# All groups' edge records loaded in the last batches of the message stage, instead of group by group in the first layer

## What was changed

SP loads the records of all groups in the last seven batches of the message stage, 19 groups a batch (`REC_STEP`), behind the edge types of two batches on. DVE then makes all of `drel_tab` in one instruction of 128x262 elements ahead of pass 0. The load of the records and the 128x2 subtraction per group are gone from pass 0. `rec_tab`, `drel_tab`, `ew16` and `node_id` are allocated outside the space that the message stage's tiles share with later ones.

```diff
+        REC_STEP = -(-NG // (NMB - REC_AT - 2))
...
-        rec_in = [sem(f"rec_in{i}") for i in range(RING)]
+        rec_in = sem("rec_in")
...
-        drel_done = PerGroup("drel_done", (0,))
...
                     sp.dma_start(dst_row[0, 0:E].rearrange("(p c) -> p c", p=EP), typf[:, :]).then_inc(rec_out, 16)
+                    sp.wait_ge(pads_out, 48)
+                    sp.wait_ge(e0_ready, 1)
+                    sp.wait_ge(rec_out, 32)
+                for g in range((b - REC_AT - 2) * REC_STEP, min((b - REC_AT - 1) * REC_STEP, NG)):
+                    if g >= 0:
+                        e0 = sp.value_load(e0_row[0:1, g:g + 1], min_val=0, max_val=E)
+                        sp.dma_start(rec_tab[:, g, :, :].rearrange("p k f -> p (k f)"),
+                                     rec[bass.ds(e0, GE), :].rearrange("(p k) f -> p (k f)", k=K)).then_inc(rec_in, 16)
             for q in range(2):
                 sp.wait_ge(msg_out[q], 16 * ((NMB - q + 1) // 2))
-            sp.wait_ge(rec_out, 32)
-            sp.wait_ge(pads_out, 48)
-            sp.wait_ge(e0_ready, 1)
...
-                    if p == 0:
-                        sp.dma_start(rec_tab[:, cut(g, 1), :, :].rearrange("p a k f -> p (a k f)"),
-                                     rec[bass.ds(e0, GE), :].rearrange("(p k) f -> p (k f)", k=K)).then_inc(rec_in[u], 16)
...
+            dve.wait_ge(rec_in, 16 * NG)
+            link(nc.vector.tensor_tensor(out=drel_tab[:, :, :], in0=rec_tab[:, :, :, 1].bitcast(f32),
+                                         in1=group_base[:, :].unsqueeze(2).to_broadcast((P, NG, K)), op=ALU.subtract))
...
-            def drel_of(g, u, n):
-
-                dve.wait_ge(rec_in[u], rec_count(0, u, n))
-                rel = rec_tab[:, cut(g, 1), :, 1].bitcast(f32).rearrange("p a k -> p (a k)")
-                nc.vector.tensor_scalar(col(drel_tab, g), rel, group_base[:, cut(g, 1)],
-                                        None, ALU.subtract).then_inc(drel_done.sem, 1)
...
-                    if p == 0:
-                        dve.wait_ge(drel_done.sem, drel_done.at(0, g))
...
-                            (9, outer.offset), (4, inner.variance), (8, outer.variance), (0, drel_of)])
+                            (9, outer.offset), (4, inner.variance), (8, outer.variance)])
```

More of the change, by code:

```diff
@@ L138, in gnn_kernel @@
         val, tot, rows_s, rows_d = (walk_rows[:, q, :] for q in range(4))
+        rec_tab = sb("rec_tab", [P, NG, K, 4], i32)
+        drel_tab = sb("drel_tab", [P, NG, K])
+        ew16 = sb("ew16", [P, 4, K, PARTS + 1], bf16)
+        node_id = sb("node_id", [P, NG, J])
         stage_ctx = ctx.enter_context(ExitStack())
@@ L169, in gnn_kernel @@
         xb = sb("xb", [P, RING, J, D])
-        rec_tab = sb("rec_tab", [P, NG, K, 4], i32)
         G = sb("G", [P, RING, K, D])
@@ L186, in gnn_kernel @@
         hx = sb("hx", [P, 4, J, D])
-        drel_tab = sb("drel_tab", [P, NG, K])
         ew_tab = sb("ew_tab", [P, NG, K])
@@ L197, in gnn_kernel @@
         th = sb("th", [P, 4, K])
-        ew16 = sb("ew16", [P, 4, K, PARTS + 1], bf16)
         ew_rest = sb("ew_rest", [P, 4, K])
         dst_bc = sb("dst_bc", [P, RING, GE])
-        node_id = sb("node_id", [P, NG, J])
         deg_tab = sb("deg_tab", [P, NG, J, 2])
@@ L395, in gnn_kernel @@
         FREE = {0: (base_done, H_done), 1: (sum_done,), 2: (xd_done,), 3: (sT_done, o_done), 4: (sum_done,), 5: (agg_done,), 6: (agg_done,)}
-        def rec_count(p, u, n):
-            return n * 16 + 16
         def G_count(p, u, n):
```

## The program it belongs to

```python
# layer 0: typed messages, then two norms
out = x @ w_self.T + b_self + segment_sum(xr[edge_type, src] + relation_bias[edge_type], dst)
x = layernorm(x + (norm(out) * ln_gamma + ln_beta))
# layer 1
x = layernorm(x + relu((x + segment_sum(x[src], dst)) @ W + b))
# layer 2: edge weight from an MLP, then a normalised convolution
ew = sigmoid(gelu(concat(x[src], x[dst]) @ mlp_w1 + mlp_b1) @ mlp_w2 + mlp_b2)
x = layernorm(x + segment_sum((x @ conv_w)[src] * dinv[src] * ew * dinv[dst], dst) + self_loops + conv_b)
# layer 3: two rounds with a weight from edge_attr and the question
for _ in range(2):
    h = 0.5 * h + 0.5 * segment_sum(h[src] * edge_sim, dst) / deg
x = layernorm(x + h)
```

## Where the time went without the edit

| what | before |
|---|---|
| median of 3 runs (lowest to highest) | 3403.65 us (3401.23 to 3405.53) |
| the profiled execution's own time | 3401.79 us |
| its span | 3400.0 us, 69514 instructions |
| busy over the span: PE, DVE, POOL, ACT | 2897.8 (85%), 2387.3 (70%), 1940.7 (57%), 1620.2 us (48%) |
| busy in the 100 us from 800 on (pass 0): DVE, PE, POOL, ACT | 100.00, 76.46, 73.27, 73.59 us |
| busy in the 75 us from 500 on (last message batches): PE, DVE | 72.31, 35.74 us |

### Its profile

The page is one execution under the profiler, slowest core; times in us unless marked ns, Lnnn a source line. Parts: engine busy times, 40 slices in busy tenths (PEclk is TensorE's granted clock), DMA queues, the critical chain, the costliest instruction groups (busy, mean ns, idle before and its releaser), DMA issues.

```text
span 3400.0 us, 69514 instructions
## 1 busy us (share of the span) xinstructions
PE 2897.8 (85%) x20825; PEld 2449.6 (72%) x20825; DVE 2387.3 (70%) x9607; ACT 1620.2 (48%) x4536; POOL 1940.7 (57%) x1949
## 2 busy tenths in 40 slices
PE   6999998877777799998999961139999788879999
PEld 5889997766666577776777751127777688879999
DVE  7977774999999677776655565557777533337776
ACT  0011110677777555554444435558888511125555
POOL 4455531677777666655555510026666477767776
PEclk9999998899999899999999985569999899999999
DMA  2234422444444455555554538875555577768887
GB/s 68 59 106 110 111 73 62 123 130 132 131 129 126 130 174 170 172 170 148 137 136 137 136 89 291 290 232 177 170 171 171 155 208 197 214 203 271 270 271 223
DMA packets 428935, 550.24 MB, mean 162 GB/s; under 512 B 82120, under 2 KB 401195, under 8 KB 428542
## 3 DMA queue, kind: packets, MB, share of 16 engines
q1 hardware_dynamic: 297989, 356.74, 35.6%
q0 software_dynamic: 48192, 98.79, 11.1%
q10 hardware_dynamic: 82361, 89.98, 7.5%
HBM read 377.40 MB, written 167.87 MB: 160 GB/s over the span
## 4 chain that ended last, share of the span: by engine, by line
PE 51%; DMA 5%; issue 3%; SPq 3%; POOL 3%; DVE 1%; ACT 1%; ACTq 0%; POOLq 0%; DVEq 0%
PE bank L1394 10%; PE bank L1379 7%; PE bank L1465 6%; PE bank L1400 5%; PE bank L1373 4%; PE bank L1444 3%; PE bank L1526 3%; POOL G L767 3%; PE bank L1377 3%; PE bank L1473 2%; DMA G<-x,rec_tab 2%; PE bank L1482 2%; PE bank L1474 2%; DMA xa<-x 2%; SPq L609 1%
## 5 line engine op out<-in xcount | busy, mean ns | idle before, releaser
L767 POOL DMA_INDIRECT G<-x,rec_tab x786 | 755.1, 961 | 464.8 <-issue 166.9
L767 POOL DMA_INDIRECT G<-x2s,rec_tab x262 | 253.8, 969 | 423.6 <-SPq L642 289.1
L1315 PE MATMUL bank<-w_rel,xm 128*128 128x128 f32 x3920 | 493.6, 281 | 0.0
L1379 PE MATMUL bank<-G,S 128*128 128x128 f32 x3144 | 484.4, 277 | 0.0
L1315 PEld LDWEIGHTS bank<-w_rel,xm 128*128 128x128 f32 x3920 | 456.2, 193 | 13.2
L1187 DVE TENSOR_SCALAR sT<-dst_bc,node_id 128x256 f32<-128x256 f32 (+1 forms) x786 | 232.2, 351 | 288.9 <-PE bank L1465 173.3
L1379 PEld LDWEIGHTS bank<-G,S 128*128 128x128 f32 x3144 | 419.5, 194 | 0.0
L1394 PE MATMUL bank<-S,G 128*128 128x384 f32 x1048 | 385.4, 491 | 31.1 <-DMA xa<-x 21.4
L1123 DVE TENSOR_SCALAR S<-node_iota,drel_tab,simw_tab 128x384 f32<-128x384 f32 x524 | 228.7, 480 | 230.5 <-PE bank L1379 230.1
L1373 PE MATMUL bank<-xa,half_ident 128*128 128x128 f32 x1572 | 312.5, 281 | 75.0 <-DMA G<-x,rec_tab 49.2
L1123 DVE TENSOR_SCALAR S<-node_iota,drel_tab 128x384 f32<-128x384 f32 (+1 forms) x786 | 374.2, 517 | 0.6 <-issue 0.5
(11 more groups left out here) (196 smaller groups left out, 5916.3 us busy)
## 6 DMA issues: line engine op xcount, KB each, us to landing
xa<-x SPq DMA_DIRECT2D x655, 192.0 KB
x<-o SPq DMA_DIRECT2D x393, 192.0 KB
dst_bc<-dst_row SPq DMA_DIRECT2D x262, 128.0 KB
x2s<-o ACTq DMA_DIRECT2D x131, 192.0 KB
h<-o ACTq DMA_DIRECT2D x131, 192.0 KB
xa<-h SPq DMA_DIRECT2D x131, 192.0 KB
xb<-x SPq DMA_DIRECT2D x131, 192.0 KB
xa<-in_x_dram SPq DMA_DIRECT2D x130, 192.0 KB
```

What stands on the lines that cost most here:

```text
L767: pool.indirect_dma_start(G[:, u, k, :], None, ps["gather"], bass.IndirectOffsetOnAxis(ap=rec_tab[:, g, k, 0:1], axis=0)).then_inc(G_in[u] ...
L1315: ins = nc.tensor.matmul(to, xm[:, b % 2, r_, c * MC:(c + 1) * MC], w_rel[:, r_ * D:(r_ + 1) * D], start=False, stop=(r_ == R - 1))
L1379: ins = nc.tensor.matmul(bj(u % 4)[:, j, :], S[:, u, k, j, :], G[:, u, k, :], start=False, stop=(k == K - 1))
```

## A guess before measuring

The prediction took DVE to bound pass 0 and PE the last message batches, with SP falling behind there: 3403.65 + 58 (later x load) - 26 (subtraction gone) = 3435 us, 8 in 10 between 3398 and 3458.

## Timing with the edit

Change in run time: +2.1%.

The changed kernel takes 3475.38 us (median of 4 runs, 3472.0 to 3477.68), the kernel before 3403.11 us: ratio 1.0211, 95% interval 1.0198 to 1.0224. The profiled execution took 3477.68 us, its span is 3475.9 us.

The account below looks back on a forecast made before the run.

Parts of the forecast that it names:

- The direction and the cause of the loss: Last message batches: 19 record loads take SP 20.7 us against a 10.85 us batch, so SP falls behind; slower 0.82.
- Its size: Start of pass 0: SP's 131 loads at 1.09 us each move the first x load from 580.52 to about 639, 58 us later.
- hidden as forecast: Message stage: edge types come late for the last three batches, hidden because the last batch ends before SP finishes at 638 us.
- The step that failed: Pass 0 on DVE: removing the subtraction gives back an estimated 0.2 us a group, 131 x 0.2 = 26 us less.
- The other side: Pass 0: other stretched DVE instructions wait less too, giving back 83 us against 58, so 3379 us; chance of faster 0.11.
- the false credit: Pass 0: the 26 us taken off the sum for the removed subtraction, 0.2 us for each of 131 groups.

## Review

### Why the prediction was wrong

**The direction and the cause of the loss were right.** The prediction took SyncE's sequencer as what holds the kernel once 19 record loads stand in each of the last message batches, since that is about twice what a batch lasts. That is the main cause of the 72 us. Of SyncE's time 131 loads at 1.14 us each take about 150 us, the seven batches meant to hold them last 76 us, and the first load of x in pass 0, which stands behind them, is issued at 650.33 us and no longer at 580.52. With the move of the loads alone, and the subtraction left as it was, the kernel took 3472.03 us against 3475.38 for the whole change and 3403 before. With the same number of loads at fixed rows, which leaves out the read of each group's offset and with it which records belong to a group, it took 3400.61 us. With only eight loads a batch moved, and the other 75 groups' loads and all subtractions left in pass 0, it took 3401.79 us.

**Its size was too small.** The prediction put that load of x at 639 us, 58 us later; it came 70 us later. The loads with the edge types between them took 150.9 us (494.63 to 645.53) where the prediction had 144.8, since a load costs 1.14 us and not 1.09. Between the last record load and the first load of x SyncE needs 4.8 us of its own, for which the prediction had 1. And the first block began 1.2 us late. The edge types came late for four batches, not three, and that was hidden as forecast.

**The step that failed: 0.2 us a group of the subtraction come back in pass 0, 26 us less.** The prediction credited pass 0 with 26 us for the subtraction that left it, and pass 0 gave back 0.6 us (554.5 to 553.9). With the loads' cost taken away by fixed rows it was still 554.1 us. That most of the subtraction's time was waiting for POOL was read rightly. The ground given for a gain, that DVE bounds pass 0 because it is never idle there, does not hold: DVE's busy time contains the waiting inside its instructions, and with the same DVE instructions in another order pass 0 took 494.4 us. Pass 0 moved by gaps between POOL's instructions. In every second group the two instructions that make the 0/1 matrix S and the small `nba` of the inner norm each pass only with the end of a POOL instruction of 1.0 us, and only a shift that reaches the next gap counts. Without the subtraction S came 0.29 us sooner and waited 0.27 us longer. With a second subtraction pass 0 grew by 63 us; with S moved ahead of the statistics of the outer norm, 0.6 us earlier in DVE's order, it shrank by 60 us. Each time that is one POOL instruction in two groups: they took 9.19 and 7.21 us where they had taken 8.18.

**The other side** that the prediction named, all stretched instructions falling into a better phase for 83 us, did not come. Its kind is real, as the kernel with S moved ahead shows (60 us), but the change missed it: S came 0.04 us behind the start of the POOL instruction (`r`, at 876.59 us) that it would have had to beat. That a slightly larger saving at this place would have tipped it was not tried.

Without the false credit the sum would have been 3462 us, and with the 69.8 us measured ahead of pass 0 in place of 58 it would have been 3473 us.

### What to carry to other kernels

A load at an offset read at run time cost the issuing sequencer more in reading and address here (0.80 of 1.14 us) than in the issue (0.34 us). Before such loads are moved into a stage whose queue looks idle, multiply their number by the whole time of one and compare it with the stage's length. What stands behind them in the same order, here the edge types and then the first loads of the next pass, is delayed by the excess.

An engine that is busy all the time may be waiting inside its instructions, as DVE was here. Look for instructions of one shape with two durations, and for ends that coincide with another engine's. Where they do, a cut in the work pays only if it reaches the next gap, and changing the order may pay where the cut does not.

### What the runs showed of the hardware

- A record load at an offset from a register took 1.14 us of SyncE, at a fixed row 0.52 us, with transfers of the same size (4 KB). The instruction that issues it took 0.34 us with the register and 0.43 us at the fixed row, in the median.
- A 128x2 subtraction on DVE took 0.19 us at least, and 1.05 us where a POOL instruction of 1.00 us lay beside it. Adding one a group lengthened a pass by 63 us, removing one changed it by under 1 us (0.6).
- TensorE's granted clock from 700 to 1000 us, in pass 0, was 0.91 of full speed in the kernel before and 1.00 with S moved ahead of the second statistics. It is not shown to have shortened pass 0: in that stretch of the kernel before, no engine waits for TensorE, and TensorE waits 66.8 us for ACT's `hx`.
- In the changed kernel, from the last message batch to pass 0 (585 to 650 us), TensorE was busy 12.29 of 65 us and the granted clock was 0.59 in the mean, so it lay at the lower of its two levels (1.2 of 2.4 GHz) most of the time. Pass 0 was no longer for it (553.9 us against 554.5).
